# Attention's values summed two steps at a time, constant ones laid by DMA, and a bias product in bf16

**Profiler page.** The page is one execution under the profiler, slowest core; times in us unless marked ns, Lnnn a source line. Parts: engine busy times, 40 slices in busy tenths (PEclk is TensorE's granted clock), DMA queues, the critical chain, the costliest instruction groups (busy, mean ns, idle before and its releaser), DMA issues.

```text
span 683.7 us, 9317 instructions
## 1 busy us (share of the span) xinstructions
PE 529.3 (77%) x2967; PEld 280.7 (41%) x2970; DVE 500.8 (73%) x1364; ACT 317.8 (46%) x628; POOL 156.1 (23%) x185
## 2 busy tenths in 40 slices
PE   6384859899999999988572799878698793899710
PEld 2262411222223222223351577666465453677510
DVE  6999669678888998937887375767887967556712
ACT  1232410567677666767431467746133101477610
POOL 3303000000000000000037720736000046702635
PEclk8597855799999999999985689969799965699955
DMA  9000591960300000000021562421000003362522
GB/s 282 23 1 4 126 167 73 131 146 30 122 1 1 2 1 1 2 2 2 28 112 57 174 174 74 118 77 51 0 1 1 1 32 106 110 200 75 140 65 73
DMA packets 54159, 47.63 MB, mean 70 GB/s; under 512 B 5600, under 2 KB 45600, under 8 KB 53856
## 3 DMA queue, kind: packets, MB, share of 16 engines
q1 hardware_dynamic: 33504, 30.32, 17.3%
q0 software_dynamic: 4224, 8.59, 4.2%
q10 hardware_dynamic: 16384, 8.13, 4.2%
HBM read 26.12 MB, written 20.60 MB: 68 GB/s over the span
## 4 chain that ended last, share of the span: by engine, by line
PE 41%; DVE 28%; issue 10%; POOL 6%; DMA 6%; ACT 6%; SPq 2%; POOLq 0%; ACTq 0%; DVEq 0%
PE ps L637 6%; PE ps L627 6%; PE ps L609 5%; DVE arena L686 5%; PE ps L1084 4%; PE ps L1064 4%; POOL rows_in L976 4%; PE ps L1045 2%; POOL arena L1001 2%; DVE stat L246 2%; ACT arena L1136 2%; PE ps L1072 2%; DVE arena L1644 2%; DVE xl L274 2%; SPq L590 1%
## 5 line engine op out<-in xcount | busy, mean ns | idle before, releaser
L746 ACT ACTIVATE arena<-ps 128x512 f32<-128x512 f32 x256 | 137.1, 602 | 94.2 <-PE ps L627 93.5
L686 DVE TENSOR_REDUCE arena<-ps 128x1 f32<-128x512 f32 x256 | 160.7, 681 | 26.5 <-PE ps L609 25.9
L609 PE MATMUL ps<-arena 96*128 96x512 bf16 x256 | 106.8, 426 | 9.0 <-DMA arena<-att_parts 6.9
L627 PE MATMUL ps<-arena 99*128 99x512 bf16 x256 | 96.2, 391 | 8.2 <-DMA arena<-arena 6.8
L976 POOL DMA_INDIRECT rows_in<-xl,route x64 | 61.9, 968 | 158.0 <-DVE route L932 80.6
L1001 POOL DMA_INDIRECT arena<-rows_out,route x64 | 60.7, 948 | 96.6 <-DMA rows_out<-arena 66.7
L637 PE MATMUL ps<-arena 128*32 128x512 f32 x512 | 69.1, 612 | 1.2 <-ACT arena L746 0.7
L627 PEld LDWEIGHTS ps<-arena 99*128 99x128 bf16 x256 | 24.7, 99 | 85.7 <-ACT arena L746 59.9
L609 PEld LDWEIGHTS ps<-arena 96*128 96x128 bf16 x256 | 25.5, 100 | 59.5 <-DVE arena L686 39.3
L1174 DVE TENSOR_REDUCE arena<-arena 128x4 f32<-128x512 f32 (+1 forms) x32 | 21.2, 663 | 36.4 <-ACT arena L1126 36.4
L1136 ACT ACTIVATE arena<-ps,route 128x128 f32<-128x128 f32 x124 | 46.6, 460 | 2.3 <-PE ps L1072 2.1
(11 more groups left out here) (261 smaller groups left out, 875.8 us busy)
## 6 DMA issues: line engine op xcount, KB each, us to landing
arena<-rows_in SPq DMA_DIRECT2D x28, 256.0 KB, 4.7
rows_out<-arena ACTq DMA_DIRECT2D x28, 256.0 KB, 2.5
rows_in<-zerob SPq DMA_DIRECT2D x2, 1920.0 KB, 7.2
arena<-att_parts SPq DMA_DIRECT2D x28, 128.0 KB, 8.4
att_parts<-arena SPq DMA_DIRECT2D x12, 256.0 KB
arena<-in_consts SPq DMA_DIRECT2D x2, 1024.0 KB, 5.9
arena<-att_parts SPq DMA_DIRECT2D x4, 384.0 KB, 9.2
x<-in_x SPq DMA_DIRECT2D x4, 256.0 KB, 3.6
```

The lines of the kernel that those rows point to most:

```text
L609: pe.matmul(ps[:, bank, :], a_qs[0:96, b, h, j * P:(j + 1) * P], a_ks[0:96, b, h, keys * 512:(keys + 1) * 512], start=True, stop=True).the ...
L627: pe.matmul(ps[:, score_bank(n), :], a_ks[0:99, b, h0 + h4, i * P:(i + 1) * P], a_qs[0:99, b, h0 + h4, half * 512:(half + 1) * 512], start ...
L686: nc.vector.tensor_reduce(a_nm[:, k % 2, o % 2, k // 2:k // 2 + 1], ps[:, bank, :], AX.X, ALU.max, negate=True).then_inc(a.mpu, 1)
L746: nc.scalar.activation(a_p[:, n % 16, :], ps[:, score_bank(n), :], ACT.Exp, scale=0.25).then_inc(a.ex, 1)
```

**Old kernel.**

| | before |
|---|---|
| median of 3 runs | 688.82 us (683.46 to 690.1) |
| the profiled execution's own time | 685.72 us |
| its span | 683.7 us |
| mean granted TensorE clock | 0.844 |
| TensorE matmul busy | 529.3 us (77%) |
| VectorE busy | 500.8 us (73%) |
| ScalarE busy | 317.8 us (46%) |
| GpSimd busy | 156.1 us (23%) |

**Computes.**

```python
x = x + 0.5 * ffn(layernorm(x))          # token-shifted feed-forward
x = x + attention(layernorm(x))          # 8 heads, head size 16, softmax
x = x + 0.5 * ffn(layernorm(x))
x = x + 0.5 * experts(x)                 # 16 experts, the best 2 for each token
x = x + linear_attention(x)              # decayed key-value state, out @ Wo.T + bo
x = x + 0.5 * experts(x)
```

```python
scores = einsum('bhsd,bhtd->bhst', q, k) / sqrt(dk)
p = softmax(scores)
att = einsum('bhst,bhtd->bhsd', p, v)
out = att.reshape(S, B, D, H).sum(axis=-1).reshape(B, S, D)
```

**Modification.** There are three parts. The values of two steps are summed together, behind the third score of every second step (and the rest at the end). The ones in rows 96 to 98 of the keys come by DMA from a tile of ones in place of GpSimd memsets, and the memsets of the values' padding go to the start of GpSimd's program. The bias of linear attention's output enters TensorE as three bf16 parts on partitions 0, 32 and 64 of a tile that GpSimd makes, instead of one f32 row.

```diff
                         if k == 0 and o % 2 == 0:
-                            pe.wait_ge(a.stack[o // 2], 16 * 9)
+                            pe.wait_ge(a.stack[o // 2], 16 * (9 if o % 4 else 10))
...
-                    if h4 == 2 and step:
+                    if h4 == 2 and step and step % 2 == 0:
+                        values(step - 2)
+                        values(step - 1)
+                    if h4 == 2 and step == NSC // 4 - 1:
                         values(step - 1)
...
         def att_pool_set(pool):
-            nc.gpsimd.memset(a_ks[96:99, 0, :, :], 1.0).then_inc(a.onesk, 1)
-            pool.wait_ge(a.onesk, 1)
-            nc.gpsimd.memset(a_v[:, :, :, DK:32], 0.0).then_inc(a.onesk, 1)
-            pool.wait_ge(a.onesk, 2)
-            nc.gpsimd.memset(a_v[:, :, :, DK:DK + 1], 1.0).then_inc(a.onesk, 1)
-            pool.wait_ge(a.onesk, 3)
-            pool.wait_ge(n1.stat, n1.stats[1] + 1)
-            nc.gpsimd.memset(a_ks[96:99, 1, :, :], 1.0).then_inc(a.onesk, 1)
+            nc.gpsimd.memset(a_v[:, :, :, DK:32], 0.0).then_inc(a.onesv, 1)
+            pool.wait_ge(a.onesv, 1)
+            nc.gpsimd.memset(a_v[:, :, :, DK:DK + 1], 1.0).then_inc(a.onesv, 1)
+
+        def att_sync_ones(sp, b):
+            sp.dma_start(a_ks[96:99, b, :, :].rearrange("p h s -> p (h s)").rearrange("p (a c) -> p a c", c=P),
+                         bc(onesb[0:3, :].unsqueeze(1), [3, NH * S // P, P])).then_inc(a.stack[2 * b], 16)
...
-                self.pe.matmul(ps[:, 4 + g % 2, :], cc("ones")[0:1, :], bc(rc("bo")[0:1].unsqueeze(1), [1, 4, P]), start=True, stop=False)
+                self.pe.wait_ge(s_set, 9)
+                self.pe.matmul(ps[:, 4 + g % 2, :], onesb[0:96, :], bc(bo3[:, :].unsqueeze(1), [96, 4, P]), start=True, stop=False)
...
+            sp.wait_ge(s_set, 5)
+            att_sync_ones(sp, 0)
             att_sync_stack(sp, 0, True, (0, 1))
             att_sync_stack(sp, 1, True, ())
+            sp.wait_ge(n1.stat, n1.stats[1] + 1)
+            att_sync_ones(sp, 1)
             att_sync_negmax_rows(sp, 0, 1)
...
+        def out_bias_parts(steps):
+            bo, rest = rc("bo")[0:96], route_f(0, P)[0:96]
+            parts = [arena_b(31360 + P // 2 * i, P)[0:96] for i in range(3)]
+            steps.step(nc.gpsimd.tensor_copy(parts[0], bo))
+            steps.step(nc.gpsimd.tensor_tensor(rest, bo, parts[0], ALU.subtract))
+            steps.step(nc.gpsimd.tensor_copy(parts[1], rest))
+            steps.step(nc.gpsimd.tensor_tensor(parts[2], rest, parts[1], ALU.subtract))
+            steps.step(nc.gpsimd.memset(bo3[:, :], 0.0))
+            steps.step(nc.gpsimd.tensor_copy(bo3[0:1], parts[0][0:1]))
+            steps.step(nc.gpsimd.tensor_copy(bo3[32:33], parts[1][32:33]))
+            nc.gpsimd.tensor_copy(bo3[64:65], parts[2][64:65]).then_inc(s_set, 1)
+
         @block.gpsimd
         def _(pool):
             nc.gpsimd.memset(xt[:, :, 0:PAD], 0.0).then_inc(s_set, 1)
             nc.gpsimd.memset(zerob[:, :], 0.0).then_inc(s_set, 1)
+            att_pool_set(pool)
             pool.wait_ge(s_w, 48)
...
             pool.wait_ge(s_set, 8)
-            att_pool_set(pool)
             lin_pool_swap(pool)
-            att_pool_negmax(pool, Steps(pool, s_p))
+            steps = Steps(pool, s_p)
+            out_bias_parts(steps)
+            pool.wait_ge(s_set, 9)
+            att_pool_negmax(pool, steps)
...
-            pe.wait_ge(a.onesk, 4)
+            pe.wait_ge(a.onesv, 2)
```

More of the change, by code:

```diff
@@ L84, in build @@
         pick = sb("pick", [24, 8, P], BF16)
+        bo3 = sb("bo3", [96, P], BF16)
         ge = sb("ge", [NE, 2, P])
@@ L461, in build @@
             stack = [sem(f"a_stack{i}") for i in range(4)]
-            onesk = sem("a_ones_set")
+            onesv = sem("a_ones_set")
             mp, mpu = sem("a_ring_filled"), sem("a_ring_taken")
```

**After the run.** Run time went up by 0.58%.

The kernel became slightly slower: 689.49 us against 686.48 us (medians of 42 runs each), a ratio of 1.0058 with a 95% interval of 1.004 to 1.0077. The profiled execution took 686.64 us (span 684.6 us, mean granted clock 0.854). The 42 runs of the kernel before have a lower median than the three that stood ahead (688.82 us).

A forecast was written before the change was run, and what follows sets the result against it. It took VectorE to bound the front and, through its row maxima, attention, where TensorE only looks like the bound. Gains of 12.6 us against 13 us lost made about zero, taken slightly to the good: 687 us, range 675 to 698.

The forecast's parts named there:

- The front, 8.3 us at the first memset and about 3 at the second: Before attention: without GpSimd's fills of ones, VectorE gains 8.3 us at the first and only about 3 us at the second.
- The bias product, 1.3 us: On linear attention's chain: the bias product, twice 1.05 us before, may get 1.3 us shorter.
- How pairs cost time: In attention: three banks hold 1.8 us of work, a pair lasts about 1.9; VectorE idles about 1.05 us, full banks hold TensorE.
- What pairs cost in all, 13 us over some 26 pairs: In attention: 6.3 us per pair instead of 5.77 over some 26 pairs, 13 us lost; saved tile-shape changes are within that.
- The sum, about zero and taken slightly to the good: Whole kernel: 12.6 us gained against 13 us lost, about zero, taken slightly to the good, 687 us.
- Maxima with more slack than reckoned, and 676 us: Rival in attention: pairs cost nothing and the front's gain stands, 676 us; faster by over 1% was given 0.34.

**Why the prediction was right in its mechanism and wrong in the sum.**

The prediction said 687 us, a shade faster; the kernel became 0.58% slower (689.49 against 686.48 us). The main cause is that the values of two steps, summed back to back, make attention 14.7 us longer (209.38 to 224.05 us when only this is added to the rest of the change), and the rest gives back less than that (13.5 us lost by the medians, 10.5 gained). With the pairs alone put into the old kernel the time was 706.46 us against 683.42; with the pairs alone taken out of the new one it was 676.03 us.

*The front, 8.3 us at the first memset and about 3 at the second: right.* VectorE's next instruction after the first memset starts 22.41 - 14.14 = 8.27 us sooner, and the step behind the second stretch lost 7.5 - 4.2 = 3.3 us, not the 7 us of the memset, because ScalarE's four tiles and two passes then end last. The first score comes 11.57 us sooner. The Trainium skill, page "SBUF — State Buffer", section "Who interferes with whom", says that VectorE in its modes that use two ports and GpSimd hold a common pair of ports for a whole instruction while the other stands. The trace agrees: a 0.17 us instruction lasted 6.86 us beside a memset of 6.96 us that had started first. Which mode it ran in the trace does not say.

*The bias product, 1.3 us: right.* Its two pieces on the chain went from 1.05 us each to 0.32 and 0.22 us, 1.6 us in all. It was not run by itself.

*How pairs cost time: right while row maxima are taken.* TensorE fills three PSUM banks with raw scores, the ring, and VectorE takes the maxima from them. The prediction held that VectorE would idle about 1.05 us behind a pair and that full banks would hold TensorE before it. The trace has 1.09 us, in places 1.4 us, and TensorE's waits for maxima rose from 1.5 to 8.6 us. Halving the maxima's length turned a pair without other work beside it from 5.96 us to 5.44 us, less than two single steps (5.69 us). Over five octets (eight score steps each) that ran nearly all at the full clock, it made the cost of the pairs fall from 9.4 to 3.6 us.

*What pairs cost in all, 13 us over some 26 pairs: mis-sized, and this is the step that failed.* Its own working, 0.53 us for each of 26 pairs, is 13.8 us. Added to the rest of the change, the pairs made attention 14.7 us longer: 12.1 while maxima are taken, close to that working, and 2.6 in the tail behind the last raw score, where the prediction put the other five pairs at nothing. There ScalarE, which makes the exponentials, starves: its waits for scores in the tail went from 8.7 to 12.6 us. (Added to the old kernel, the pairs made attention 17.9 us longer, with 6.9 us more at the clock's lower level.) Part of the 12.1 us also has a cause that the prediction left out. At an octet's start the scores wait for the rows of maxima, which come back by DMA, and pairs at the octets' edges delay them. These are the first scores of the second and third octet, in the kernel before and then in the kernel after (start us, us, engine, line, operation, and in brackets the idle time before):

```profile
149.43 0.39 PE L627 MATMUL ps<-arena 99*128 99x512 bf16 x1 [1.41 <-DMA arena<-arena]
175.17 0.39 PE L627 MATMUL ps<-arena 99*128 99x512 bf16 x1 [1.26 <-DMA arena<-arena]
```

```profile
138.17 0.39 PE L628 MATMUL ps<-arena 99*128 99x512 bf16 x1 [2.50 <-DMA arena<-arena]
166.68 0.39 PE L628 MATMUL ps<-arena 99*128 99x512 bf16 x1 [2.58 <-DMA arena<-arena]
```

All such waits rose from 6.8 to 9.7 us. With halved maxima, these two were 2.49 and 2.77 us with pairs at the octets' edges and 1.39 and 1.77 us without.

*The sum, about zero and taken slightly to the good: wrong in its sign.* The front and the bias gained 12.9 to 13.2 us in the traces, as forecast. Attention lost 16.8 us: the 14.7 of the pairs, and 2.1 that the new kernel loses too when it sums the values behind every step, nearly all of it where the granted clock fell for 3.41 us. But 12.6 us gained and 13 or 13.8 lost was already a small loss; that it became a gain of 1.8 us had no row behind it. That 687 us lies 2.5 us from the measured 689.49 is in part luck, since the prediction started from 688.82 us, and the median of 42 runs of the old kernel is 686.48 us.

*Maxima with more slack than reckoned, and 676 us:* this did not happen; 676.03 us is what the same kernel takes without pairs.

*What stays open.* Starved maxima are not the whole of it. With halved maxima the pairs still cost 12.2 us (666.62 against 654.37), 11.7 of them in attention. There the clock was at its lower level (1.2 of 2.4 GHz) for 23.0 us with pairs and for 9.3 us with single blocks (the values summed behind every step), and a pair took 3.58 us at that level instead of 1.92. By an estimate from these numbers the clock took at most 6.8 of the 11.7 us. Of the 11.7 us, 5.2 went when only the tail had single blocks again, and 3.5 more when the octets' edges had them, but the time at the lower clock fell too, to 15.8 and 7.6 us. No run separates the clock from the order of work, or shows whether the pairs bring the clock down. For the changed kernel itself the clock does not explain the 14.7 us: its attention had 12.5 us at the lower level, and 13.1 us with single blocks.

**What to carry to other kernels.**

When an engine that fills a short ring does another job in between, the ring's depth times the consumer's time must cover that job. Here it is three banks at 0.62 us, 1.9 us, of which about 1.4 are left when the block starts, against 1.85 us for the block and 0.65 us more until the next maximum can start; the producer looks busy all the while (TensorE 164 of 182 us). Summing work in larger blocks saved 0.25 us for a pair where consumers had slack, and cost 0.27 us and more where they had none. Work out the sum also at the edges of a stage and behind its end, where other consumers take over.

**What was not expected of the hardware.**

Two blocks of value sums back to back take 1.92 us, and two alone 1.06 us each. Beside these 0.2 us, a pair without other work beside it saves a little more, where TensorE changes between tile shapes once there and back instead of twice: 5.44 against 5.69 us for the same work. The Trainium skill, page "TensorEngine Tiling (Array Packing)", section "Key Properties", says that a change of tiling mode drains TensorE. The 0.25 us of a pair fit that, but the draining itself is not seen in the trace.

TensorE's granted clock sometimes fell to its lower level (1.2 of 2.4 GHz) around a wait at an octet's start. With pairs and half maxima TensorE waited 2.87 us for rows at the third octet, and the clock was at the lower level from 155.25 to 162.07 us: score and raw score matmuls that otherwise start 0.22 us apart stood 0.42 us apart, and the pair took 3.58 us instead of 1.92 us. At the same place the changed kernel waited 2.58 us, and its clock fell for 3.41 us (its pair took 3.19 us). With single blocks it waited 1.68 us, and the clock also fell for 3.41 us; the kernel before waited 1.26 us, and it did not fall. At the second octet, the changed kernel waited 2.50 us, and it did not fall.
